# LayerNorm in the mixture stage: the inverse standard deviation moves from ScalarE (logarithm and exponential) to POOL (power)

## The edit

ScalarE no longer computes `exp(-0.5 * ln(sum/192 + eps))`. POOL computes it in three operations of 128x4 right before it multiplies the rows by the result: the sum times 1/192, plus eps, to the power of -0.5. POOL sets two constants at the program's start for it. ScalarE's function and its two calls, after block 40 and in the opening phase, go away.

```diff
+        over_h = sb("over_h", [128, 1])
+        minus_half = sb("minus_half", [128, 1])
...
+            pool.memset(over_h[:, :], 1.0 / H)
+            pool.memset(minus_half[:, :], -0.5)
...
             def norm_h(n):
+                pool.wait_ge(hvar_ready, n.count(1, 1))
+                pool.tensor_tensor(sm_vln, sm_var, over_h[:, 0:1].to_broadcast([128, TILES]), ALU.mult
+                                   ).then_inc(hmean_ready, 1)
+                pool.wait_ge(hmean_ready, n.count(1, 1))
+                pool.tensor_tensor(sm_vln, sm_vln, epst[:, 0:1].to_broadcast([128, TILES]), ALU.add
+                                   ).then_inc(hln_ready, 1)
+                pool.wait_ge(hln_ready, n.count(1, 1))
+                pool.tensor_tensor(sm_rstd, sm_vln, minus_half[:, 0:1].to_broadcast([128, TILES]), ALU.pow
+                                   ).then_inc(hrs_ready, 1)
                 pool.wait_ge(hrs_ready, n.count(1, 1))
                 pool.tensor_tensor(xf, xf, over_tiles(sm_rstd), ALU.mult).then_inc(xf_ready, 1)
...
-            def inverse_std(n):
-                act.wait_ge(hvar_ready, n.count(1, 1))
-                act.activation(sm_vln, sm_var, ACT.Ln, bias=epst[:, 0:1], scale=1.0 / H).then_inc(hln_ready, 1)
-                act.wait_ge(hln_ready, n.count(1, 1))
-                act.activation(sm_rstd, sm_vln, ACT.Exp, scale=-0.5).then_inc(hrs_ready, 1)
...
-                        if b == ACT_RSTD:
-                            inverse_std(n)
...
-                if u == 14:
-                    inverse_std(p)
```

More of the change, by code:

```diff
@@ L246, in lm_tower @@
         hvar_ready = sem("hvar_ready")
+        hmean_ready = sem("hmean_ready")
         hln_ready = sem("hln_ready")
```

## The computation

```python
def _layernorm(x, axis=-1, eps=1e-05):
    m = jnp.mean(x, axis=axis, keepdims=True)
    v = jnp.var(x, axis=axis, keepdims=True)
    return (x - m) / jnp.sqrt(v + eps)
...
    h = _L0_tok_ref(...)                       # 4096 tokens x 192
    h = h + _L0_attn_ref(_layernorm(h), ...)   # the 16 layers
    h = h + _L0_ffn_ref(_layernorm(h), ...)    # the mixture
    return h
# _L0_ffn_ref, for every token and each of 8 subspaces:
#   z = xf @ P; scores of 64 experts; softmax over the best 4;
#   h = gelu(z @ W1 + b1); y = h @ W2 + b2; sum weighted by the softmax;
#   out = gelu(comb @ G1 + g1b) @ G2 + g2b
```

## Baseline

| | us |
|---|---|
| time, median of 3 runs (lowest to highest) | 12531.76 (12529.19 to 12539.1) |
| the profiled execution, own time | 12520.12 |
| the profiled execution, span | 12518.3 |
| PE, DVE, ACT, POOL busy | 11159.7, 10317.2, 9744.7, 9743.9 |
| GELUs of the mixture (L1018, 688 + 336 of 128x512) | 454.3 + 231.7 |
| DVE's products in the mixture (L1347, 1024 of 128x512) | 667.5 |

### Its profile

One profiled execution on the slowest core, in us unless ns is written; L12 is line 12 of the kernel. 1 busy time (PEld: TensorE's weight loads), 2 busy tenths in 40 slices (PEclk: granted clock), 3 DMA queues, 4 the chain that ended last, 5 costly groups with the idle time before them and its releaser, 6 DMA issues.

```text
span 12518.3 us, 203961 instructions
## 1 busy us (share of the span) xinstructions
PE 11159.7 (89%) x64280; PEld 6787.2 (54%) x64368; DVE 10317.2 (82%) x8503; ACT 9744.7 (78%) x20557; POOL 9743.9 (78%) x4933
## 2 busy tenths in 40 slices
PE   4999999999999999999999999999999999977777
PEld 2555555555555555555555555555555555542222
DVE  6888888888888888888888888888888888877777
ACT  5878878887887887887887887888887888856666
POOL 5888888888888888888888888888888888851110
PEclk7999999999999999999999999999999999988898
DMA  2111111111111111111111111111111111110000
GB/s 62 52 47 56 56 44 58 56 46 55 55 48 52 59 44 56 56 48 53 58 45 53 59 45 55 55 48 53 58 48 53 56 48 52 55 33 15 12 16 14
DMA packets 591682, 605.88 MB, mean 48 GB/s; under 512 B 47729, under 2 KB 580898, under 8 KB 590242
## 3 DMA queue, kind: packets, MB, share of 16 engines
q1 hardware_dynamic: 587554, 585.62, 14.6%
q0 software_dynamic: 3072, 6.30, 0.2%
HBM read 568.73 MB, written 10.49 MB: 46 GB/s over the span
## 4 chain that ended last, share of the span: by engine, by line
POOL 39%; issue 23%; PE 22%; DVE 13%; ACT 2%; POOLq 1%; DVEq 0%; DMA 0%; ACTq 0%; SPq 0%
POOL state L600 31%; DVE state L1138 5%; PE b_bank L1468 5%; PE y_bank L1481 4%; POOL exp_t L625 3%; POOL xn_rs L591 2%; PE b_bank L1665 2%; POOL dt_w L614 2%; PE y_bank L1646 2%; PE c_bank L1513 2%; DVE u_buf L1101 2%; POOL gated L607 1%; PE k_bank L1421 1%; PE f_bank L1413 1%; DVE u_buf L1109 1%
## 5 line engine op out<-in xcount | busy, mean ns | idle before, releaser
L600 POOL TENSOR_TENSOR state<-state,c_bc 128x1024 f32<-128x1024 f32 x3072 | 7639.3, 2490 | 1405.9 <-DVE state L1138 1389.1
L1138 DVE TENSOR_TENSOR_SCAN state<-decay,b_bank 128x1024 f32<-128x1024 f32 x3072 | 6992.9, 2280 | 1703.1 <-PE b_bank L1468 1652.2
L834 ACT ACTIVATE decay<-dt_w,ea 128x508 f32<-128x508 f32 x6144 | 4025.9, 708 | 228.0 <-DVE state L1138 192.8
L1468 PE MATMUL b_bank<-d_b,dtu_t 64*128 64x256 f32 x24576 | 3555.2, 408 | 388.7 <-DVE state L1138 158.9
L1481 PEld LDWEIGHTS y_bank<-ident,state 128*128 128x128 f32 x24576 | 2838.4, 143 | 1257.7 <-issue 1118.8
L1481 PE MATMUL y_bank<-ident,state 128*128 128x128 f32 x24576 | 3314.1, 279 | 8.9 <-POOL state L600 7.8
L1468 PEld LDWEIGHTS b_bank<-d_b,dtu_t 64*128 64x128 f32 x24576 | 2160.4, 190 | 1090.5 <-issue 671.8
L847 ACT ACTIVATE d_b<-id,bt 128x64 f32<-128x64 f32 x8192 | 2055.4, 335 | 0.0
L1413 PE MATMUL f_bank<-xn_rs,win 96*128 96x512 f32 x1536 | 897.4, 713 | 142.2 <-POOL xn_rs L591 138.5
L1347 DVE TENSOR_TENSOR d_b<-d_b,b_bank 128x512 f32<-128x512 f32 x1024 | 667.5, 685 | 269.0 <-PE b_bank L1665 210.0
L775 ACT ACTIVATE exp_t<-u_buf 128x512 f32<-128x512 f32 x384 | 239.4, 624 | 637.4 <-DVE u_buf L1101 637.4
(11 more groups left out here) (222 smaller groups left out, 11393.5 us busy)
## 6 DMA issues: line engine op xcount, KB each, us to landing
c_bc<-c_scratch SPq DMA_DIRECT2D x1024, 512.0 KB, 3.7
win<-in_w_in_dram SPq DMA_DIRECT2D x16, 576.8 KB, 4.3
c_scratch<-bct SPq DMA_DIRECT2D x512, 8.0 KB, 1.5
wbk<-in_w_back_dram SPq DMA_DIRECT2D x16, 288.0 KB, 4.2
xn_rs<-dt_w SPq DMA_DIRECT2D x32, 128.0 KB, 2.3
xn_rs<-state SPq DMA_DIRECT2D x32, 128.0 KB, 2.3
xn_rs<-win SPq DMA_DIRECT2D x32, 128.0 KB, 2.3
h_scratch<-c_bc SPq DMA_DIRECT2D x4, 768.0 KB, 3.4
```

The lines of the kernel that those rows point to most:

```text
L600: pool.tensor_tensor(s_j, s_j, c_bc[:, QN * q:QN * q + QN, 2 * S * pr:2 * S * (pr + 1)].rearrange("p n (b t) -> p b n t", b=2), ALU.mult). ...
L834: act.activation(decay[:, grp % 3, :, n, 1:S], nd[:, :, 1:S], ACT.Exp, scale=ea[:, a:a + 1]).then_inc(decay_full, 1)
L1138: dve.tensor_tensor_scan(state[:, j % RS, :, :, :].rearrange("p a n t -> p (a n t)"), decay[:, j // 2 % 3, 2 * pr:2 * pr + 2, :, :].rearra ...
L1468: ins = pe.matmul(out_v, dtu_t[rows, i, 2 * pr + h, :], d_b[rows, pr, h, QN * q:QN * q + QN, :], start=True, stop=True)
```

## Measured

Run time stayed within half a per cent, down by 0.43%.

| | before | after |
|---|---|---|
| time, median of 6 runs each (us) | 12534.22 (12529.19 to 12539.1) | 12479.64 (12468.17 to 12492.33) |
| span of the profiled execution (us) | 12518.3 | 12466.4 |

The ratio is 0.9957, with a 95% interval from 0.9947 to 0.9968: 40 to 66 us faster, 54.6 us by the medians.

A forecast was written before the change was run, and what follows sets the result against it. The prediction took the mixture's pipeline of short rings to be held up by ACT's table-load pause, with no engine having a long backlog. Seven chunks at 5.3 us (37 us) plus the opening made about 39 us: 12492 us, range 12476 to 12510.

The forecast's parts named there:

- The pause lies on the path: Mixture, each chunk: ACT's 4.4 us stretch of table loads, logarithm and exponential holds up PE, idle 3.42 us before its matmul.
- What a chunk loses: Mixture, around ACT's loads: 5 GELU blocks behind, 4.4 us, plus PE's slowed matmuls less later catching up; 5.3 us a chunk.
- POOL has room for it: Mixture's LayerNorm: three small POOL operations, at most 1.47 us each, would end by 11439.3, earlier than before the change.
- the strongest way to the other side: Mixture: POOL's power takes some 15 us a call, PE waits 9 us more per chunk, about 12595 us; slower had chance 0.04.
- The opening phase: Start of the mixture stage: removing the same loads there should give another 1 to 3 us.
- The sum: Whole kernel: 37 us for seven chunks plus the loads at the stage's start, about 39 us gained.

## Afterwards

### Why the prediction was right

The main cause: in each of seven chunks ScalarE no longer leaves its GELUs for three table loads, a logarithm and an exponential, a pause that all other engines of the pipeline had to wait out and behind which TensorE's clock fell. The pause itself is worth 4.63 us a chunk and the lower clock behind it 2.02 us. Together that is 6.65 us a chunk and 46.6 us in all by the two traces, beside a measured 40 to 66 us for the whole program. With a logarithm and an exponential of constants put back on ScalarE while POOL kept the power, the kernel took 1.0003 of the time before (0.9994 to 1.0013), with chunks of 512 tokens taking 168.28 us against 168.21 before and 161.56 after. With the two replaced by copies, which need no table, in the kernel before, the ratio was 0.9960 (0.9946 to 0.9974).

- **The pause lies on the path.** The prediction took this from PE's 3.42 us of idle time with ScalarE as the releaser. It holds: the chunks of the two traces differ only ahead of the projection of the next chunk, and by the whole 6.65 us. With only an exponential of constants put back on ScalarE, which made a pause of 2.80 us, a chunk was still 2.57 us longer where the clock stayed at full. The rings between the engines bridge next to nothing of it.

- **What a chunk loses.** The prediction put it at 5.3 us: 4.4 us for five GELUs missing, three in the 7 us with the loads and two in the 7 us at the lower clock, and 0.9 us net for PE's slowed matmuls and for what is caught up later. Measured are 6.65 us, so the mechanism was right and this term too small. The pause is 4.63 us of it: that much longer than in the kernel after were the chunks (166.19 us) when PE's idle time was filled with spare matmuls and the clock stayed at full. The lower clock is the other 2.02 us (168.21 less 166.19). Two things made the estimate small. Eight GELUs in 7 us is not the pace of this stretch: where the pause is gone ten and nine are done in its two windows, so that eight were missing and not five. And nothing is caught up later: in the second chunk the kernel before is 7.50 us behind when PE turns the rows, and still 7.50 us at the projection. A likely reason is that PE has no room there: in the kernel after it is busy for 11.51 of 12 us behind the inverse (11426 to 11438), VectorE and ScalarE for 10.36 each. The ends of matmuls are modelled in the profile, and no run gives PE more room to show it.

- **The clock after the pause.** In the second chunk of the kernel before PE was busy for 0.93 of 4 us, and its granted clock went from 1.00 to 0.50, from 2.4 to 1.2 GHz, some 2 us after it had begun again, for about 6 us. Matmuls of 512 columns in bf16 then start 0.43 us apart (11445.15 and 11445.58) in place of 0.22 (11435.71 and 11435.93). These are the distances that the Trainium skill has in "TensorE: Matmul & The Clock Gate", section "Wait — 56ns, not 53.3ns?": 426.7 ns at the low clock and 215.7 ns at the full one; the trace agrees.

- **POOL has room for it.** The prediction bounded each small operation by 1.47 us. In the second chunk they took 0.20, 0.20 and 1.02 us, and the rows were ready at 11426.77, 4.6 us before PE's first turn (11431.41). That a slow power would make PE wait for the rows, the strongest way to the other side, didn't happen: it assumed some 15 us for the power, which took 1.02.

- **The opening phase.** The prediction gave it 1 to 3 us; it is about 0.5. From the table load of the inverse RMS to the first chunk's start it takes 35.84 us before and 35.37 us after. There only two loads go, since the one back to the GELU stays (11228.04 before, 11222.98 after), and ScalarE's first load began ahead of its data, so that from the variance's end (11162.07) to the multiplication (11164.43) only 2.4 us passed, and on POOL it is 1.8 us (11157.52 to 11159.29).

- **The sum.** Predicted were 37 us for the chunks and 2 for the opening, 39 in all; the traces show 46.6 and 0.5. The measured medians differ by 54.6 us, so the time came out 12.4 us below the forecast of 12492 us, inside the range with 3.6 us to spare. The two profiled executions differ by 51.9 us, of which 4.6 us arise ahead of the mixture (the table load of the inverse RMS starts at 11144.50 before and at 11139.94 after), where the change does nothing but two small memsets. That part is spread from run to run: in two kernels with the same instructions as the kernel before up to there, the one with the spare matmuls and the one with the copies, this load started at 11133.81 and at 11146.30. The interval of 40 to 66 us holds 47 as well.

Every table load of these traces took 1283 ns, and from the start of the first to the next GELU 4.42 us passed in the second chunk: three loads of 1.28 us, 0.30 and 0.20 us of work, and some hundredths between. The Trainium skill's page "ScalarE: Activation LUTs", section "What ACT_TABLE_LOAD costs", states about 1283 ns for the load and about 1380 ns more for a drain, 2.66 us for each switch. The trace agrees on the load and shows nothing of the drain here. By this figure of the Trainium skill three switches would have taken some 8 us, an estimate; the measurement decides.

In this kernel the logarithm and the exponential each got a load of its own. The Trainium skill's page "ScalarE: Activation LUTs", section "Table sets: the hidden batching unit", has both in one set, so that together they need one load. The measurement decides, and a program's trace has to be read for its loads.

### What to carry to other kernels

Look for table loads in the middle of a run of equal activations. Here a small operation of 128x4 cost the whole of the way out and back, and it could be moved to an engine with idle time (POOL's power, 1.02 us). In this pipeline, with short rings and PE busy for 96% of the stretch, a pause of ScalarE counted in full for all engines, and since TensorE fell idle with it, its lower clock afterwards cost some 2 us on top of 4.6. Two table loads more are left in each chunk of the kernel after (at 11350.98 and 11381.65 in the second), and 256 under two lines of the layers (L764 and L770, 328.4 us of ScalarE's time); no run takes these away. For a small effect in a long kernel compare the periods of the loop between two traces, and take their mean: with the loads in place it was 168.21 and 168.28 us in two kernels, while whole runs of one kernel lay up to 45 us apart.

### What the runs showed of the hardware

- Behind a pause of 2.80 us on ScalarE (two table loads and an exponential), in which PE was idle for 1.80 us, the granted clock fell in six chunks of seven; in one it stayed at full. Not each pause of the same length has the same effect, and the cost per chunk followed the mean clock of the 12 us behind it (2.57 us at 1.00, 3.68 to 4.26 at 0.86, 4.93 to 5.59 at 0.72).
- Fourteen spare matmuls of 128x512 bf16, 3.2 us, issued while PE waited behind ScalarE's pause, kept the clock at full in all seven chunks and made the kernel faster than without them (ratio 0.9987, 0.9977 to 0.9997), though they compute nothing.
- POOL's power of 128x4 takes 1.02 us, five times as long as its multiplication or addition of the same shape (0.20 us).
